# Last attention layer rebuilt as a stream of two-head steps, with an earlier weight load, later collections and shared semaphore clearing

**Profile.** One profiled execution on the slowest core, in us unless ns is written; L12 is line 12 of the kernel. 1 busy time (PEld: TensorE's weight loads), 2 busy tenths in 40 slices (PEclk: granted clock), 3 DMA queues, 4 the chain that ended last, 5 costly groups with the idle time before them and its releaser, 6 DMA issues. The chain is left out here.

```text
span 4719.1 us, 60282 instructions
## 1 busy us (share of the span) xinstructions
PE 3659.5 (78%) x21518; PEld 2005.2 (42%) x21518; DVE 2633.7 (56%) x5720; ACT 2131.2 (45%) x3846; POOL 657.0 (14%) x431
## 2 busy tenths in 40 slices
PE   5996899958998945661899986688468777776887
PEld 2443334324554534551455555588422222113444
DVE  3661577758777742224566565100269787884554
ACT  3553344525555501110566664122137676664554
POOL 0000100000000005223000000311315444440000
PEclk8997999969999957995999998699779888887887
DMA  4000100010000003662000000377434333340000
GB/s 134 1 1 7 34 1 1 1 37 1 1 1 1 1 7 135 219 215 90 6 6 1 2 1 1 142 274 275 163 99 157 122 137 123 135 141 17 0 0 18
DMA packets 149970, 319.48 MB, mean 68 GB/s; under 512 B 19031, under 2 KB 74120, under 8 KB 144712
## 3 DMA queue, kind: packets, MB, share of 16 engines
q1 hardware_dynamic: 125176, 172.09, 11.0%
q0 software_dynamic: 24528, 143.91, 8.5%
HBM read 277.14 MB, written 38.80 MB: 67 GB/s over the span
## 5 line engine op out<-in xcount | busy, mean ns | idle before, releaser
L2327 PE MATMUL l3x_rb<-l3x_tents,l3x_kv 128*32 128x512 f32 x2560 | 355.7, 658 | 189.7 <-ACT l3x_tents L2419 187.8
L2419 ACT ACTIVATE l3x_tents<-l3x_tents 128x2048 f32<-128x2048 f32 x240 | 454.9, 1916 | 4.6 <-DVE l3x_tents L2493 4.6
L2493 DVE TENSOR_SCALAR l3x_tents<-l3x_ixb,l3x_loc 128x2048 f32<-128x2048 f32 x320 | 418.8, 1356 | 34.7 <-DMA l3x_under<-spots 34.6
L2237 POOL TENSOR_SCALAR l3x_under<-l3x_under,l3x_bounds 128x512 f32<-128x512 f32 x80 | 293.9, 3675 | 354.3 <-DMA l3x_under<-spots 354.3
L482 DVE CUSTOM_DVE_ANT_0 l2x_biased<-l2x_scores,l2x_added 128x1024 f32<-128x1024 f32 x128 | 151.5, 1221 | 217.8 <-PE l2x_scores L394 217.6
L840 ACT ACTIVATE lb_probs<-lb_tb,lb_mcol 128x512 f32<-128x512 f32 x256 | 174.9, 687 | 196.3 <-DVE lb_tb L910 107.7
L894 DVE CUSTOM_DVE_ANT_0 lb_vb<-lb_vb,lb_added 128x512 f32<-128x512 f32 x256 | 176.1, 695 | 100.7 <-PE lb_vb L723 99.1
L2327 PEld LDWEIGHTS l3x_rb<-l3x_tents,l3x_kv 128*32 128x32 f32 x2560 | 63.6, 115 | 394.9 <-ACT l3x_tents L2419 258.5
L890 DVE TENSOR_REDUCE la_tops<-la_vb 128x1 f32<-128x512 f32 x256 | 160.2, 683 | 111.0 <-PE la_vb L723 110.1
L1580 ACT ACTIVATE l2e_hs<-l2e_bank,l2e_w 128x128 f32<-128x128 f32 x312 | 89.0, 368 | 288.0 <-PE l2e_bank L1534 288.0
L446 ACT ACTIVATE l2x_probsT<-l2x_ring 128x512 f32<-128x512 f32 x256 | 139.2, 595 | 151.9 <-PE l2x_ring L407 151.6
(11 more groups left out here) (555 smaller groups left out, 8373.0 us busy)
## 6 DMA issues: line engine op xcount, KB each, us to landing
l3x_ixb<-spots SPq DMA_DIRECT2D x80, 1024.0 KB, 4.8
l3x_under<-spots SPq DMA_DIRECT2D x320, 64.0 KB, 4.3
sent<-core_blank SPq DMA_DIRECT2D x1, 9984.0 KB, 31.7
l1e_xt<-sent SPq DMA_DIRECT2D x78, 128.0 KB, 4.4
made<-l1e_ys SPq DMA_DIRECT2D x78, 128.0 KB, 1.7
l2e_xt<-sent SPq DMA_DIRECT2D x39, 128.0 KB, 8.3
made<-l2e_ys SPq DMA_DIRECT2D x39, 128.0 KB, 1.7
setup_ctx<-in_ctx SPq DMA_DIRECT2D x1, 2048.0 KB, 8.4
```

Source lines behind the costliest of these rows:

```text
L2237: nc.gpsimd.tensor_scalar(under[u % IB][:], under[u % IB][:], bounds[:, 0:1], bounds[:, 1:2], ALU.max, ALU.min).then_inc(by_under, 1)
L2327: last = nc.tensor.matmul(t[32 * j:32 * (j + 1), :], kv[b % 2][:, n, HG * g + j, :], tents[u % TB][:, n, j, :], start=(n == 0), stop=False)
L2419: nc.scalar.activation(tents[u % TB][:, t].rearrange("p j q -> p (j q)"), tents[u % TB][:, t].rearrange("p j q -> p (j q)"), ACT.Relu).the ...
L2493: nc.vector.tensor_scalar(tents[u % TB][:, t].rearrange("p j q -> p (j q)"), ixb[u % IB][:].rearrange("p j q -> p (j q)"), loc[:, t:t + 1] ...
```

**Starting point.**

| | before |
|---|---|
| median of 3 runs | 4729.25 us (4722.85 to 4731.79) |
| profiled execution, its own time | 4720.98 us |
| span of the trace | 4719.1 us |
| busy: PE, DVE, ACT, POOL | 78%, 56%, 45%, 14% |
| l3n: first weight load issued, end of the span | 4291.46, 4719.1 us |
| l3n: start of the second batch's scores | 4438.49 us |
| granted clock, 4300 to 4446 us, 4446 to 4590 us | 0.72, 0.86 |
| l3x: VectorE busy, 3640 to 3700 us, 3850 to 3900 us | 55.31 of 60, 46.09 of 50 us |
| l3x: VectorE idle until GpSimd's `l3x_vs` (L2542) | 23.2 us, 3 times |
| zero filling of `sent` issued; first matmul of the first attention | 15.17; 50.52 us |
| first clearing of semaphores: VectorE idle | 8.9 us |

**Computes.**

```python
x = x + jnp.tanh(g_xattn[3]) * _L3_xattn_ref(ctx_1024, ctx_1024, _layernorm(x, axis=-1), mask_BxS2_if0, ...)
x = x + jnp.tanh(g_ffn[3]) * _L3_ffn_ref(_layernorm(x, axis=-1), ...)

def _L3_ffn_ref(x, router_prob, norm_w, norm_b, q_w, q_b, k_w, k_b, v_w, v_b, o_w, o_b):
    e_cnt = router_prob.shape[2]          # 4
    b, t, d = x.shape                     # 4, 512, 256
    n = t // e_cnt
    h = H                                 # 8
    scale = d ** (-0.5)
    for e in range(e_cnt):
        xe = x[:, e * n:(e + 1) * n, :]
        xn = _layernorm(xe, norm_w, norm_b)
        m = d // 2 ** e
        xm = xn[..., :m]
        qs.append(jnp.einsum('bnm,dm->bnd', xm, q_w[:, :m]) + q_b)
        ks_.append(jnp.einsum('bnm,dm->bnd', xm, k_w[:, :m]) + k_b)
        vs.append(jnp.einsum('bnm,dm->bnd', xm, v_w[:, :m]) + v_b)
    ...
    attn = jnp.einsum('bhqd,bhkd->bhqk', q, k) * scale
    attn = jax.nn.softmax(attn, axis=-1)
    attn_out = jnp.einsum('bhqk,bhkd->bhqd', attn, v)
    ...
    for e in range(e_cnt):
        sl = slice(e * n, (e + 1) * n)
        m = d // 2 ** e
        xm = attn_out[:, sl, :m]
        out = jnp.einsum('bnm,om->bno', xm, o_w[:m, :m]) + o_b[:m]
        ...                               # padded with zeros to d
        outs.append(out + x[:, sl, :])
    return jnp.concatenate(outs, axis=1)
```

**Patch.**

`nested_layer` now uses `Stream` with 64 steps of two heads (`rows=32`, 8 probability buffers, no bias buffers: the maximum is taken by a reduction straight from PSUM and the exponential reads PSUM). Scores contract over the 32 rows of one head, two heads in two row groups, instead of 128 rows with zeros in `q_own`; values write 32 columns for two heads at a time, not four. The norms of all 16 tiles are worked out at once, both norms folded into one scale and shift; the norm's weight and bias go into ScalarE's copy of the turned input, the value bias into the copy of the attention's output. The jobs of a batch lie between the steps of the one before, its output projection between those of the one after. Further, the zero filling of `sent` moves behind the first attention's weights; VectorE collects in l3x one step later (`lag=2`), and GpSimd's `differences` come a step later and after `portion`; four engines each clear a quarter of the semaphores.

```diff
@@ -81,9 +81,6 @@
             sp.wait_ge(x_in, 16)
-            sp.wait_ge(blank_ready, 1)
-            sp.dma_start(core.sent.rearrange("(j p) d -> p j d", p=P),
-                         core.blank[:].unsqueeze(1).broadcast_to([P, core.sent.shape[0] // P, D])).then_inc(core.cleared, 16)
@@ -334,20 +331,21 @@
-    def __init__(self, s, nk, steps, first, tail, keys, jobs, probs=6, turned=4, biased=4, by_vector=("proj",), lead=0, copies_first=False):
+    def __init__(self, s, nk, steps, first, tail, keys, jobs, probs=6, turned=4, biased=4, by_vector=("proj",), lead=0, copies_first=False, rows=64):
         self.nk, self.steps, self.first, self.end = nk, steps, first, steps + tail
         self.keys, self.jobs, self.lead, self.copies_first = keys, jobs, lead, copies_first
-        self.deep, self.width = nk // 512, min(nk, 512)
-        self.pairs = 2 // self.deep
+        self.pairs = 2 // (nk // 512)
+        self.rows, self.turns = rows, QT * 64 // rows
+        self.scored, self.maxed, self.exped, self.divided = s.sem("scored"), s.sem("maxed"), s.sem("exped"), s.sem("divided")
         self.scores = [s.ps(f"scores{i}", [P, nk]) for i in range(2 * self.pairs)]
         self.biased = [s.sb(f"biased{i}", [P, nk]) for i in range(biased)]
+        self.scores_used = self.maxed if biased else self.exped
         self.top, self.neg = s.sb("top", [P, 8]), s.sb("neg", [P, 8])
         self.sums, self.inv = s.sb("sums", [P, 8]), s.sb("inv", [P, 8])
-        self.scored, self.maxed, self.exped, self.divided = s.sem("scored"), s.sem("maxed"), s.sem("exped"), s.sem("divided")
         self.filled, self.kept, self.taken = s.sem("filled"), s.sem("kept"), s.sem("taken")
@@ -387,7 +385,7 @@
             if n >= self.pairs:
-                pe.wait_ge(self.maxed, 2 * (n - self.pairs + 1))
+                pe.wait_ge(self.scores_used, 2 * (n - self.pairs + 1))
             for h in range(self.blocks(n)):
@@ -412,11 +410,13 @@
                 pe.wait_ge(self.kept, self.count(("turned", 2 * n + 1, self.blocks(n) - 1)))
-                if n >= 2 * QT and n % QT == 0:
-                    pe.wait_ge(self.out_kept, n // QT - 1)
+                if n >= 2 * self.turns and n % self.turns == 0:
+                    pe.wait_ge(self.out_kept, n // self.turns - 1)
+            q, at = n * QT // self.turns % QT, n % (self.turns // QT) * 2 * self.rows
             for t in range(NT // 2) if part == 0 else range(NT // 2, NT):
                 for j in range(2):
-                    last = nc.tensor.matmul(self.out[n // QT % 2][64 * j:64 * j + 64, n % QT * P:(n % QT + 1) * P], v(n, j, t),
+                    r = at + j * self.rows
+                    last = nc.tensor.matmul(self.out[n // self.turns % 2][r:r + self.rows, q * P:(q + 1) * P], v(n, j, t),
                                             self.probsT[(2 * n + j) % len(self.probsT)][:, t * P:(t + 1) * P],
@@ -448,10 +448,11 @@
             u = 2 * n + j
-            act.wait_ge(self.maxed, 2 * n + 2)
+            act.wait_ge(self.maxed, 2 * n + 2 if self.biased else u + 1)
             if u >= len(self.probs):
                 act.wait_ge(self.filled, self.use["turned", u - len(self.probs), self.blocks((u - len(self.probs)) // 2) - 1] + 1)
-            nc.scalar.activation(self.probs[u % len(self.probs)][:, 0:self.keys(n)], self.biased[u % len(self.biased)][:, 0:self.keys(n)],
+            src = self.biased[u % len(self.biased)] if self.biased else self.scores[n % self.pairs * 2 + j]
+            nc.scalar.activation(self.probs[u % len(self.probs)][:, 0:self.keys(n)], src[:, 0:self.keys(n)],
                                  ACT.Exp, bias=self.neg[:, u % 8:u % 8 + 1],
@@ -462,9 +463,9 @@
             done = n - self.VALUES_LAG - 1
-            if self.alive(done) and done % QT == QT - 1:
+            if self.alive(done) and done % self.turns == self.turns - 1:
                 act.wait_ge(self.valued, done + 1)
-                keep(done // QT, self.out[done // QT % 2]).then_inc(self.out_kept, 1)
+                keep(done // self.turns, self.out[done // self.turns % 2]).then_inc(self.out_kept, 1)
             for key in self.jobs(n):
@@ -477,12 +478,20 @@
                 dve.wait_ge(self.scored, u + 1)
+                if not self.biased:
+                    if u >= 8:
+                        dve.wait_ge(self.exped, u - 7)
+                    nc.vector.tensor_reduce(self.neg[:, u % 8:u % 8 + 1], self.scores[n % self.pairs * 2 + j][:], AX, ALU.max,
+                                            negate=True).then_inc(self.maxed, 1)
+                    continue
                 if u >= len(self.biased):
                                                accum_out=self.top[:, u % 8:u % 8 + 1])
+            if not self.biased:
+                return
             dve.drain()
@@ -647,6 +656,10 @@
             sp.dma_start(wv_sb[:], chunked(wv)).then_inc(w_in, 16)
+            if not full:
+                sp.wait_ge(w_in, 48)
+                sp.dma_start(core.sent.rearrange("(j p) d -> p j d", p=P),
+                             core.blank[:].unsqueeze(1).broadcast_to([P, core.sent.shape[0] // P, D])).then_inc(core.cleared, 16)
             if full:
@@ -2159,9 +2172,9 @@
-        def settled(u, end):
-            return jobs(u) if u < 0 else jobs(u - 1) if 1 <= u <= U else ends if u == end else []
+        def settled(u, end, lag=1):
+            return jobs(u) if u < 0 else jobs(u - lag) if lag <= u < U + lag else ends if u == end else []
@@ -2241,10 +2254,10 @@
                         nc.gpsimd.tensor_scalar(flat, flat, 0.0, None, ALU.max).then_inc(by_pool, 1)
-                if u % UB == 4 and u // UB + 1 < B:
-                    differences(u // UB + 1)
                 if u >= 5 and (u - 5) % NK == NK - 1:
                     portion((u - 5) // NK)
+                if u % UB == 5 and u // UB + 1 < B:
+                    differences(u // UB + 1)
             portion(B * G - 1)
@@ -2603,7 +2616,7 @@
                     normalize(u // UB + 1)
-                for key in settled(u, U + 6):
+                for key in settled(u, U + 6, 2):
                     if key[0] == "off":
@@ -2614,140 +2627,189 @@
 def nested_layer(nc, core, a, gate):
...
     DH = 32
...
     QS = float(D) ** -0.5
...
+    SPAN, OS = DC * QT * 2, 3
+    steps = B * SPAN
     def widths(e):
         m = D >> e
         return [(c, min(P, m - c * P)) for c in range((m + P - 1) // P)]
+    def jobs(n):
+        b, at = n // SPAN + 1, n % SPAN
+        todo = []
+        if 0 <= b < B:
+            todo += [("x", b, c) for c in range(DC) if at == 5 + c]
+            todo += [("k", b, c) for c in range(DC) if at == 7 + c]
+            todo += [("q", b, c) for c in range(DC) if at == 9 + c]
+            todo += [("v", b, h) for h in range(2) if at == 11 + h]
+        if 2 <= b <= B + 1:
+            todo += [("proj", b - 2, e) for e in range(QT) if at == 4 + 3 * e]
+        return todo
     with ExitStack() as ctx:
         s = Scope(nc, ctx, "l3n")
...
+        st = Stream(s, S, steps, 5 - SPAN, SPAN, lambda n: S, jobs, probs=8, biased=0, rows=DH)
         w = s.sb("w", [P, 4, DC, D])
...
+        cols, bo, ones = s.sb("cols", [P, 5, DC]), s.sb("bo", [1, D]), s.sb("ones", [1, P])
+        xn, xnT = s.sb("xn", [P, QT, D]), s.sb("xnT", [P, DC, S])
+        qT, kT, v = [[s.sb(f"{n}{i}", shape) for i in range(2)] for n, shape in (("q", [P, DC, S]), ("k", [P, DC, S]), ("v", [P, QT, D]))]
+        outT = [s.sb(f"outT{i}", [P, S]) for i in range(OS)]
+        stats, mv = s.sb("stats", [P, T, 6]), s.sb("mv", [P, T, 2])
+        std, rstd, again = s.sb("std", [P, T]), s.sb("rstd", [P, T]), s.sb("again", [P, T])
+        scale, shift = s.sb("scale", [P, T]), s.sb("shift", [P, T])
+        w_in, cols_ready, spread_ready, std_ready, xn_ready = s.sem("w_in"), s.sem("cols"), s.sem("spread"), s.sem("std"), s.sem("xn")
         NW = 16 * 10
         block = ctx.enter_context(nc.Block())
         @block.sync
         def _(sp):
+            for n, m in enumerate(("q_b", "k_b", "v_b", "norm_w", "norm_b")):
+                sp.dma_start(cols[:, n, :], a[f"L3_ffn_{m} columns"]).then_inc(w_in, 16)
+            sp.dma_start(bo[:], a["L3_ffn_o_b"].rearrange("(a n) -> a n", a=1)).then_inc(w_in, 16)
             for n, m in enumerate(("q", "k", "v", "o")):
                 sp.dma_start(w[:, n], chunked(a[f"L3_ffn_{m}_w"])).then_inc(w_in, 16)
...
         @block.tensor
         def _(pe):
...
+            def job(key, t):
+                kind, b, i = key
+                if kind == "x":
+                    pe.wait_ge(xn_ready, b + 1)
                     for q in range(QT):
...
+                        last = nc.tensor.transpose(t[:, q * P:(q + 1) * P], xn[:, q, i * P:(i + 1) * P], core.ident[:])
+                elif kind in ("q", "k"):
+                    if kind == "k" and i == 0:
+                        pe.wait_ge(st.kept, st.count(("x", b, DC - 1)))
                     for e in range(QT):
                         parts = widths(e)
```

(214 more changed lines are left out.)

20 lines of the change are left out of this document (1 added, 19 removed).

**Outcome.** The kernel now needs 4.5% less time.

| | before | after |
|---|---|---|
| median | 4730.52 us (4 runs, 4722.85 to 4734.19) | 4513.51 us (4 runs, 4509.96 to 4529.74) |
| ratio, 95% interval | | 0.955 (0.9524 to 0.9576) |
| profiled execution, its span | 4720.98, 4719.1 us | 4529.74, 4528.0 us |
| last attention layer, first load issued to the store issued | 4291.46 to 4711.14: 419.7 us | 4225.88 to 4519.46: 293.6 us |
| deformable layer, first load to the next layer's first load | 870.0 us | 810.8 us |

A forecast was written before the change was run, and what follows sets the result against it. TensorE was taken to set the pace in the last attention layer, VectorE to be over 90% busy in the deformable layer between batch changes. Savings of 89 + 40 + 18 + 8 = 155 us gave 4575 us, range 4535 to 4625.

The forecast's parts named there:

- the price of the last layer's preparation: Last attention layer: preparation and output projection, warm and without value bias, 18 us a batch, 72 in all.
- the share of VectorE's waits that would come back: Deformable layer: half of 80 us of waits (projection 33, offsets 24, GpSimd 23) expected back, 40 us.
- The step time: Last attention layer: attention at the resampler's rate, 128 x 1.7 = 218 us against 231.
- The edges: Last attention layer: 13 us for first normalisation, 16 for cold first projections, 8 for last drain.
- The stream overlaps preparation with attention: Last attention layer: about 46 us of each 104 us batch period, preparation and output projection, would overlap with attention.
- Low clock in the preparation: Last attention layer before: in about 46 us of preparation and output projection, engines wait for one another at a low clock.
- Start and clearing: Kernel start: weights in by 32 us instead of holding TensorE until 50.5, 18 us saved; three clearings lose 8.
- The slower outcome: Last attention layer: narrow 32-row matmuls hold clock at half, step 6.7 us, layer 530, kernel about 4777 us; slower 0.02.

**Why the prediction was wrong in size.**

The direction was right; the size was short by 62 us (155 against 217 us) and the time, 4513.5 us, fell 21 us below the range. The step that failed most is the price of the last layer's preparation; a second is the share of VectorE's waits that would come back. The main cause of the measured gain is the last attention layer, 419.7 us before and 293.6 after; replacing that layer alone took the kernel from 4726.5 to 4607.9 us. Where the prediction missed, item by item:

- **Preparation counted once too often and too dear: 38 of the 62 us.** The prediction put preparation and output projection at 18 us for each of four batches, 72 us, and added 16 us for the first batch's projections, most of which the 72 already held. Only three batches' jobs lie in the stream, and they cost 11.3 us each, 33.9 instead of 72: the 64 steps run from 4257.7 to 4506.1 us, 248.4 us, less 64 x 3.35 = 214.5, leaves 33.9. At a granted clock of 1.00 the four q and k jobs of a batch take 6.54 us; standing alone at a clock of 0.50 they took 12.1 before, and 12.12 in the lead-in after.
- **The step time was right.** Attention at 1.7 us a head tile by the resampler's measured rate (218 us forecast, 214.5 measured). That pairs of heads make the scores cheaper and the values twice as dear was right too, though the scores' work was not quite halved: 0.53 us a head where it was 0.87, and the values 0.56 us a tile where they were 0.27. Attention alone went from 1.81 to 1.68 us a tile, 17 us of 126. The Trainium skill, "TensorE: Matmul & The Clock Gate", Part 3, says that small matmuls in distinct row groups run at the same time, with 3.07 times the rate for four. The trace agrees in kind, for two instead of four: 1.06 us for two heads' scores against 0.87 for one before, 1.64 times the rate.
- **The edges were too cheap by 8 us.** From the first load to the first transpose, with the first normalisation, 12.0 us (forecast 13), first projections standing alone 19.8 (16), drain from the last scores to the store 13.4 (8). With 214.5 and 33.9 that makes 293.6 us; the forecast was 327.
- **"The stream overlaps preparation with attention" was only a third of it.** Overlap was the mechanism that the prediction gave for the layer. With the same instructions but the preparation in one lump at each batch change, the layer took 332.6 us: overlap is worth 39.0 of the 126. The folded norms alone, put into the old loop, took off 30.0, since TensorE's idle stretch at each batch change fell from 11.9 to 2.6 us. By the traces, attention steps give 17, and the shorter preparation (24.9 us from first transpose to first scores in each batch before, 18.9, 19.1, 17.8 and 17.8 in the lump: one copy of q for four, no matmuls for the value bias) some 26. The remaining 14 or so, with the output projection and the drain among them, were not separated, and 17, 26 and 14 were not tested alone.
- **Low clock in the preparation: right, and more stubborn than it looked.** The prediction said that the old preparation runs at a low clock. Keeping TensorE busy with extra transposes during the norms, in the kernel before, did start the projections at 0.17 us a matmul instead of 0.30, but among the waits for ScalarE's copies the clock was back at 0.50 within 10 us, and the layer gained 5.4 us; the whole kernel's ratio was 0.9997 (0.9979 to 1.0016). The Trainium skill, "TensorE: Matmul & The Clock Gate", Part 1, says that "the default state is throttled, and activity releases the throttle"; the traces agree: 0.50 where projections follow an idle stretch (12.1 us for 40 matmuls), 1.00 between attention steps and, but for the last of them, for the first 30 matmuls behind the extra transposes.
- **Deformable layer: half of VectorE's waits was too little.** The prediction found the right waits, about 80 us between the batch changes, and expected 40 back; the layer fell by 59.2 (870.0 to 810.8). The waits went nearly whole: over the full layer those for the projections, for the offsets and for GpSimd's weighted values came to 105.0 us before and 25.4 after, and VectorE's idle time in all fell by 76.9. Not all of that is time gained, since the same 804 VectorE instructions took 17.7 us longer (682.5 to 700.2). With the collections one step after the jobs again, the waits for projections and offsets grew by 53.1 us and the layer by 39.8; with GpSimd's old order alone the wait for the weighted values grew by 21.3 us and the layer by 9.9. Why the instructions take longer was not tested. The layer gave 19 us more than forecast.
- **Start and clearing.** The first attention gained 23.3 us (forecast 18): TensorE's first matmul came at 28.75 us, not at 32. The three clearings together fell from 15.8 to 6.8 us of VectorE's idle time, 9.0 against 8 forecast. So 37 us more came from the last layer (33 because it took 294 and not 327 us, 4 because it had taken 420 and not 416), 19 from the deformable one, 5 from the start and 1 from the clearings: the 62 us, as far as single traces can place them.
- **The slower outcome never came near.** Matmuls on 32 rows did not hold the clock at half: in the steps it was 1.00.

**What to carry to other kernels.**

When serial work moves between the steps of a busy stream, price it at the clock of the stream, once for each batch that is really inside it: here 6.5 us for what cost 12.1 standing alone. A wait of an engine over 90% busy that executes in order can be removed nearly whole if its result is collected a step later, but count on part of it as time: here 53 us of waits were worth 40, and 21 us of another 10, since the engine's work took longer once the waits were gone. Look for a helper engine that holds ready work behind an item that still waits. And look past overlap: shortening the serial chain, here two norms folded into one scale, took 30 us off the old loop without any overlap, where the whole rebuilding took off 126.

**What was not expected of the hardware.**

- A short idle stretch did not keep the clock: with the folded norms in the old loop TensorE idled 2.57 us between projection and transposes, worked at 1.00 before and at 0.50 after. The clock need not wait for the idle stretch either: with the extra transposes behind the output projection TensorE idled at most 0.79 us at a time from 4405 to 4411 us, yet the granted clock was 0.50 from 4411 to 4417, with TensorE busy 5.84 of these 6 us, before it rose.
- With extra work ahead of it, the first 9.40 us of the preparation had a mean granted clock of 0.93 (1.00 up to 4430 us); TensorE was busy 6.42 of them, with waits of 0.81, 1.15 and 1.02 us, and the 14 us behind it ran at 0.50.
- Four engines clear a quarter of the semaphores each in 3.0 us instead of 8.9 on GpSimd alone: a factor of 3, not 4, the meeting of the engines included; in the two smaller clearings 2.5 instead of 4.6 and 1.3 instead of 2.3.
- The same 80 VectorE instructions of the deformable layer took 1734 ns each instead of 1544 once its waits were shorter; the cause stays open.
- Untouched stretches vary: the first expert layer with the clearing behind it took 539.4 to 563.5 us in the eight traces, and in the two compared most closely the longer one (553.8 against 541.6) had the lower granted clock, 0.91 against 0.98. Differences of whole kernels below that are read from layers, not from the span.
